# Linear attention: the low part of the transposed context rows, in halves on VectorE and GpSimd in every step

## The edit

In the 180 steps with fetched rows, the subtraction is split by features. VectorE makes the first 128 features (128 x 256 elements) of every step, and GpSimd the second 128 of every step, in the places that either had in its order. A new semaphore `half_done` counts GpSimd's halves (and is brought to JP + 3 by three of the memsets at the start); TensorE waits for both halves before the keys, and SyncE waits for both kinds before it goes on to a fetch, the new wait being ahead of the second of the four stores.

```diff
--- before.py
+++ after.py
@@ -144,6 +144,7 @@
 
         ctx_loaded = mem["first_loaded"]
         t_done, hi_done = sem("ctxT_done"), sem("ctxT_hi_done")
+        half_done, HALF_SHIFT = sem("ctxT_lo_half_done"), 3
         lo_done = [sem(f"ctxT_lo_done{i}") for i in range(2)]
         k_done, e_done, m_done, f_done = sem("key_done"), sem("key_exp_done"), sem("key_relu_done"), sem("key_feature_done")
         fhi_done, flo_done = sem("key_hi_done"), sem("key_lo_done")
@@ -238,6 +239,8 @@
                 sp.wait_ge(turned, p * JP + u * UJ - 3 * UJ)
                 to = dram["ctxT"][p * 4 + u].rearrange("(n c) m s -> c n m s", c=Q)
                 for m in range(NR):
+                    if m == 1:
+                        sp.wait_ge(half_done, p * JP + u * UJ - UJ + HALF_SHIFT)
                     if m >= 2:
                         sp.wait_ge(lo_done[m % 2], p * (JP // 2) + (u * UJ - UJ + 1 - m % 2) // 2)
                     sp.dma_start(to[:, :, m], squares[u % 2][m * Q:(m + 1) * Q].rearrange("p n c s -> p n (c s)")).then_inc(stored, 16)
@@ -276,13 +279,12 @@
             def context_low(p, j):
                 p, j = p + j // JP, j % JP
                 pool.wait_ge(hi_done, p * JP + j + 1)
-                if isinstance(p, int) and p == 1 and j == 0:
-                    pool.wait_ge(lo_done[0], JP // 2)
-                nc.gpsimd.tensor_tensor(squared(cT_lo, j), turned_rows(j), squared(cT_hi, j), ALU.subtract).then_inc(lo_done[0], 1)
+                nc.gpsimd.tensor_tensor(squared(cT_lo, j)[:, :, NR:DC * NR, :], turned_rows(j)[:, :, NR:DC * NR, :],
+                                        squared(cT_hi, j)[:, :, NR:DC * NR, :], ALU.subtract).then_inc(half_done, 1)
 
             def body(p, first, last):
                 for j in range(JP):
-                    if (j + AHEAD_T) % 2 == 0 and not (last and j + AHEAD_T >= JP) and not (first and j + AHEAD_T < JP):
+                    if not (last and j + AHEAD_T >= JP) and not (first and j + AHEAD_T < JP):
                         context_low(p, j + AHEAD_T)
                     if not (last and j + AHEAD_K >= JP):
                         row_low(p, j + AHEAD_K)
@@ -294,7 +296,7 @@
                                     base=0, pattern=[[-1, P]], channel_multiplier=1).then_inc(ident_ready, 1)
             nc.gpsimd.memset(mem["xs"][:, :, :], 0.0).then_inc(x_zeroed, 1)
             for i in range(3):
-                nc.gpsimd.memset(mem["ctx_hi"][:, i, :, D:D + 1].bitcast(F32), 1.0)
+                nc.gpsimd.memset(mem["ctx_hi"][:, i, :, D:D + 1].bitcast(F32), 1.0).then_inc(half_done, (JP + HALF_SHIFT) // 3)
                 nc.gpsimd.memset(mem["ctx_hi"][:, i, :, D + 1:GW].bitcast(F32), 0.0)
                 nc.gpsimd.memset(mem["ctx_lo"][:, i, :, D:GW].bitcast(F32), 0.0).then_inc(ones_ready, 1)
             hm = mem["head_mask"][:, :].rearrange("p (g e) -> p g e", e=HD)
@@ -341,6 +343,8 @@
                 p, j = p + j // JP, j % JP
                 J = p * JP + j
                 pe.wait_ge(lo_done[j % 2], p * (JP // 2) + j // 2 + 1)
+                if not by_hand(p, j):
+                    pe.wait_ge(half_done, p * JP + j + 1 + HALF_SHIFT)
                 if not (isinstance(p, int) and p == 0 and j < 2):
                     pe.wait_ge(f_done, J - 1)
                 for c in range(2):
@@ -602,7 +606,8 @@
                 if by_hand(p, j):
                     nc.vector.tensor_tensor(cT_lo[:, j % 2], t_view(j), cT_hi[:, j % 2], ALU.subtract).then_inc(lo_done[j % 2], 1)
                 else:
-                    nc.vector.tensor_tensor(squared(cT_lo, j), turned_rows(j), squared(cT_hi, j), ALU.subtract).then_inc(lo_done[j % 2], 1)
+                    nc.vector.tensor_tensor(squared(cT_lo, j)[:, :, 0:NR, :], turned_rows(j)[:, :, 0:NR, :],
+                                            squared(cT_hi, j)[:, :, 0:NR, :], ALU.subtract).then_inc(lo_done[j % 2], 1)
 
             def turn_squares(p, j):
                 p, j = p + j // JP, j % JP
@@ -701,7 +706,7 @@
                         spread_summary(p * 2, 0)
                     if not (last and j + 1 >= JP):
                         feature(p, j + 1)
-                    if by_hand(p, j + AHEAD_T) or (j + AHEAD_T) % 2 and not (last and j + AHEAD_T >= JP):
+                    if not (last and j + AHEAD_T >= JP):
                         context_low(p, j + AHEAD_T)
                     if not first:
                         if j == 3:
```

## What the kernel has to compute

```python
def _feature_map(x):
    return jnp.where(x > 0, x + 1.0, jnp.exp(x))
# x (32, 56, 256), kv = ctx (32, 1500, 256); 16 heads of 16 features
q = query @ Wq.T
gate = jax.nn.sigmoid(query @ Wg.T + bg)
k, v = jnp.split(kv @ Wkv.T, 2, axis=-1)
q, k = _feature_map(heads(q)), _feature_map(heads(k))
kv_summary = jnp.einsum('bhsd,bhse->bhde', k, heads(v))
k_sum = k.sum(axis=-2)
z = 1.0 / (jnp.einsum('bhld,bhd->bhl', q, k_sum)[..., None] + EPS)
out = (merge(jnp.einsum('bhld,bhde->bhle', q, kv_summary) * z) * gate) @ Wo.T
...
x = x + _L0_xattn_ref(_layernorm(x), ctx, Wq, Wg, bg, Wkv, Wo)   # the stage of this change
x = x + _L0_ffn_ref(_layernorm(x), ...)                          # 8 experts, top 2
x = x + _L1_xattn_ref(_layernorm(x), ctx, mask)                  # softmax attention
x = x + _L1_ffn_ref(_layernorm(x), w1, w2, w3)                   # quantized gated network
```

## Baseline

| | |
|---|---|
| time, median of 3 runs | 1528.15 us (1527.69 to 1529.79) |
| profiled execution: time / span | 1526.79 us / 1525.0 us |
| busy over the span: TensorE / VectorE / ScalarE / GpSimd | 1369.5 / 1246.2 / 990.7 / 697.9 us |
| busy in the 500 us from 200 to 700: TensorE / VectorE / ScalarE / GpSimd | 480.09 / 431.25 / 414.62 / 273.19 us |
| granted TensorE clock in that stretch | 1.00 |

### Its profile

The page is one execution under the profiler, slowest core; times in us unless marked ns, Lnnn a source line. Parts: engine busy times, 40 slices in busy tenths (PEclk is TensorE's granted clock), DMA queues, the critical chain, the costliest instruction groups (busy, mean ns, idle before and its releaser), DMA issues. The chain is left out here.

```text
span 1525.0 us, 35403 instructions
## 1 busy us (share of the span) xinstructions
PE 1369.5 (90%) x11119; PEld 1214.6 (80%) x11119; DVE 1246.2 (82%) x2941; ACT 990.7 (65%) x2085; POOL 697.9 (46%) x952
## 2 busy tenths in 40 slices
PE   7899999999999999999529999999987799999994
PEld 6899999999999999999419999999984455555552
DVE  5888888888888888887789999999964677777774
ACT  5788888888888888887418777777743333333231
POOL 3355555555555555554534454444423334343321
PEclk9999999999999999999659999999997999999997
DMA  8678777777787777774155767677656799898960
GB/s 175 164 210 223 217 217 209 217 204 221 213 219 205 221 203 224 205 224 140 56 183 169 234 201 243 208 224 238 195 152 169 185 256 255 249 268 247 250 181 10
DMA packets 174679, 308.17 MB, mean 202 GB/s; under 512 B 13557, under 2 KB 123469, under 8 KB 174634
## 3 DMA queue, kind: packets, MB, share of 16 engines
q1 hardware_dynamic: 165369, 292.42, 67.2%
q0 software_dynamic: 3552, 9.70, 3.1%
q10 hardware_dynamic: 5712, 5.51, 1.0%
HBM read 250.96 MB, written 56.62 MB: 202 GB/s over the span
## 5 line engine op out<-in xcount | busy, mean ns | idle before, releaser
L273 POOL TENSOR_TENSOR ctx_lo<-ctx_first,ctx_hi 125x512 fp32r<-125x512 f32 x192 | 256.1, 1334 | 156.8 <-ACT ctx_hi L513 156.8
L55 PE MATMUL ps_k<-wk_hi,cT_hi 128*128 128x256 f32 x768 | 228.9, 298 | 19.8 <-DVE cT_lo L605 10.3
L629 DVE TENSOR_TENSOR fk_lo<-fk,fk_hi 125x512 fp32r<-125x512 f32 x192 | 184.1, 959 | 63.7 <-ACT fk_hi L521 60.9
L57 PE MATMUL ps_k<-wk_hi,cT_lo 128*128 128x256 f32 x768 | 215.0, 280 | 0.0
L56 PE MATMUL ps_k<-wk_lo,cT_hi 128*128 128x256 f32 x768 | 214.9, 280 | 0.0
L281 POOL TENSOR_TENSOR cT_lo<-cT_in,cT_hi 128x512 fp32r<-128x512 f32 x90 | 120.3, 1336 | 179.3 <-ACT cT_hi L496 179.3
L1172 POOL CAST wo_hi<-wo 128x256 fp32r<-128x256 f32 x231 | 110.8, 484 | 173.5 <-PE ps_h L57 173.5
L55 PEld LDWEIGHTS ps_k<-wk_hi,cT_hi 128*128 128x128 f32 x768 | 145.4, 189 | 34.0 <-issue 27.9
L521 ACT ACTIVATE fk_hi<-fk 125x512 fp32r<-125x512 f32 x192 | 120.6, 628 | 76.8 <-DVE fk L623 76.2
L1288 ACT ACTIVATE ex_h<-ps_h,bias 128x256 f32<-128x256 f32 x231 | 110.1, 477 | 74.1 <-PE ps_h L57 68.4
L57 PEld LDWEIGHTS ps_k<-wk_hi,cT_lo 128*128 128x128 f32 x768 | 145.7, 190 | 0.0
(11 more groups left out here) (328 smaller groups left out, 4279.5 us busy)
## 6 DMA issues: line engine op xcount, KB each, us to landing
ctxT<-squares SPq DMA_DIRECT2D x240, 192.0 KB, 3.2
cT_in<-ctxT SPq DMA_DIRECT2D x60, 768.0 KB, 4.6
ctx_first<-in_ctx SPq DMA_DIRECT2D x63, 672.0 KB
wi<-in_L_ffn_Wi SPq DMA_DIRECT2D x21, 1408.0 KB, 7.3
wo<-in_L_ffn_Wo SPq DMA_DIRECT2D x21, 1408.0 KB, 9.1
cT_back<-ctxT SPq DMA_DIRECT2D x30, 768.0 KB, 5.7
ctx_second<-in_ctx SPq DMA_DIRECT2D x24, 896.0 KB
c_ctx<-in_ctx SPq DMA_DIRECT2D x24, 896.0 KB
```

Source lines behind the costliest of these rows:

```text
L55: nc.tensor.matmul(out, lhs[0], rhs[0], start=start, stop=False)
L57: return nc.tensor.matmul(out, lhs[1], rhs[0], start=False, stop=stop)
L273: nc.gpsimd.tensor_tensor(mem["ctx_lo"][:, j % 3, :, 0:D], rows(j), mem["ctx_hi"][:, j % 3, :, 0:D], ALU.subtract).then_inc(clo_done, 1)
L629: nc.vector.tensor_tensor(fk_lo[:, j % 2], fk[:, j % 2], fk_hi[:, j % 2], ALU.subtract).then_inc(flo_done, 1)
```

## On the chip

Run time went up by 1.0%.

The kernel became slower: 1543.96 us (median of 4 runs, 1541.33 to 1545.74) against 1527.92 us. The ratio is 1.0101, with a 95% interval of 1.0084 to 1.0119. The profiled execution took 1543.49 us with a span of 1541.7 us. From VectorE's feature operation of step 12 to that of step 191, start to start in the timeline, it is 647.5 us before and 665.5 us after: 18.0 us more in 179 steps, 0.10 us a step. The whole loss lies in this stage.

The account below looks back on a forecast made before the run. TensorE was taken to bound the linear attention, so only its waits could be won: 8 us from shorter pieces, less 3 us for mutual hold and later VectorE turns, from 1527.92 us to a forecast of 1523 us, range 1513 to 1537.

Parts of the forecast that it names:

- TensorE sets the pace and only its waits can be won or lost: Linear attention, roughly the first 705 us: TensorE is busy 96% of the time, so only what it waits for can be won.
- The ceiling drawn from its waits for the low part: Waits of 8.0 us behind VectorE and 6.3 us behind GpSimd, scaled to 180 steps: at most some 19 us to win.
- GpSimd's half takes about 670 ns, VectorE's 380 to 500 ns: Low-part subtraction: GpSimd's 1338 ns in even steps falls to about 670, VectorE's 949 ns in odd steps to 380 to 500.
- The low part is there 0.3 us sooner in odd steps and 0.6 us in even ones: Shorter pieces complete the low part sooner, removing a third to a half of TensorE's 14.3 us of waits: 8 us in all.
- The fixed cost of smaller pieces grows a little, off the path: VectorE's fixed cost, now paid in every step, grows a little without lying on the path that sets the time.
- The mutual hold and the later VectorE turns take 3 us back: VectorE and GpSimd hold each other up, and even steps wait for VectorE's order behind the feature operation: 3 us off the gain.
- The way to the other side, VectorE's half behind both GpSimd operations and 0.1 us more in each of 180 steps, 1546 us at the worst and 1536 us more likely: Engines collide every step, TensorE waits longer and its third wait before the keys adds to it; slower given 0.27.

## Review

### Why the prediction was wrong

**The main cause.** The change gave GpSimd a new operation in every odd step, half of the subtraction that makes the low part (`cT_lo`), directly in front of the one it had there (`ctx_lo`), and VectorE and GpSimd do not run these subtractions side by side: a VectorE one begun while GpSimd runs waits until GpSimd's operation has ended. With nothing else altered in the kernel before, one more 128x256 GpSimd operation in odd steps, on data of its own and awaited by no engine, made it slower by 0.71% (interval 0.47 to 0.94%), some 11 of the 16 us. Halves in odd steps alone, which take work from VectorE, cost 0.97%. The changed kernel with GpSimd's piece cut to a quarter, all order and waits kept, took 1525.5 us, 0.29% less than the kernel before in place of 1.01% more, though that takes work from GpSimd in even steps too. The timelines tell the hold operation by operation: 250 of the 251 VectorE subtractions that took over 0.15 us more than alone, in the kernels before and after, ended 0.53 to 0.56 us (512 elements) or 0.27 to 0.29 us (256) behind the end of the GpSimd operation. The Trainium skill, "SBUF — State Buffer", section "SBUF: two separate sides", has the rule: the port pair that the two engines share goes by an exclusive lock, so that a VectorE operation with two SBUF inputs (against a GpSimd operation that reads SBUF), or in a two-port mode, and a GpSimd operation block each other for a whole instruction. The trace agrees: the held subtractions end a constant time, to 0.03 us, behind GpSimd's, and a held pair of small operations, 1.47 us in place of 0.34 us, ended 0.02 us behind it. The operations that take an input from PSUM were not held: the feature operation (`fk`) took 653 ns on average before and after.

What the hold costs is not its sum. With the added GpSimd operation VectorE was busy 426.61 of the 500 us from 200 to 700, before 431.25, and its two large subtractions were shorter on average; but the small operations of the summary (`kvs`, 8 columns) went from 276 to 542 ns, TensorE's weight loads waited 10.9 us for the feature operation in place of 2.2 us, and its matmuls 12.7 us for VectorE's low part in place of 8.0 us. Its wait for GpSimd's low part did not grow (5.1 us, before 6.3 us). So the holds moved to places for which TensorE waits. That this is the whole way from GpSimd's operation to the time is read from these waits and not isolated by a run.

**The second cause.** A half costs VectorE 0.41 us alone, where the whole costs 0.69 us. With only this altered (odd steps in two pieces) the kernel took 0.25% more (0.11 to 0.4%). With the 0.71% that makes 0.96%, near the 1.01% measured, but the costs do not simply add: halves in odd steps alone had 0.97% without this one, and in even steps alone 0.49%, which together is more than the change.

**The third cause.** In even steps the low part now has to wait for VectorE to come to its half. In step 2 of the twelve that make a pair of batches, VectorE's half began 1.49 us after the end of the high part (`cT_hi`) on average, behind a subtraction, two transposes and the feature operation, and the low part was complete after 2.33 us, where GpSimd's whole had been after 1.65 us; TensorE's matmuls waited 7.3 us there over steps 12 to 190, and not at all before. The kernel with halves in even steps alone, in which GpSimd has nothing new to do, has the same (7.4 us). This is seen in the traces, but its share of the loss was not isolated.

**Point by point.**
- *TensorE sets the pace and only its waits can be won or lost:* right. It was idle 19.9 us in a stretch of 500 us before and 28.4 us after. The ceiling drawn from its waits for the low part (14.3 us in that stretch) looked only at the gain; the same waits had no such bound upward and grew to 22.4 us.
- *GpSimd's half takes about 670 ns, VectorE's 380 to 500 ns:* both too low where it counts. They took 825 and 598 ns on average, holds included; 0.41 us for VectorE's is its time alone.
- *The low part is there 0.3 us sooner in odd steps and 0.6 us in even ones:* this step failed, and the forecast of 1523 us with it. From the end of the high part to the complete low part it took 1.37 in place of 1.41 us in even steps, and 1.91 in place of 1.71 us in odd ones. VectorE's piece of odd steps became shorter, from 0.94 to 0.55 us, but began at 1.09 in place of 0.77 us. The prediction priced the operations and took the moment at which VectorE gets to them as nearly fixed. In steps 2 and 5 of the twelve, in which TensorE came to wait, the low part was 0.68 and 0.58 us later.
- *The fixed cost of smaller pieces grows a little, off the path:* wrong. TensorE's matmuls waited for VectorE's low part 21 times in the 500 us before and 45 times after, so VectorE's time is on the path, and two pieces in place of one cost 0.25%.
- *The mutual hold and the later VectorE turns take 3 us back:* both were seen, and mis-sized. The hold was priced for the two halves, which are released together. It acts on all of VectorE's work that meets GpSimd's run: the mean of the small summary operations went from 276 to 693 ns and that of the feature low part from 956 to 1051 ns. The net was 16 us lost and not 5 us won.
- *The way to the other side, VectorE's half behind both GpSimd operations and 0.1 us more in each of 180 steps, 1546 us at the worst and 1536 us more likely:* the size came, 18.0 us in 179 steps and 1544 us. The way was partly another: TensorE does not wait in each step but in four of twelve, and its third wait is nothing. With the third wait, and a memset of next to no length in VectorE's place, in even steps, the kernel took 0.999 of the time before (0.9981 to 1.0).

**What stays open.** In which steps the hold costs most was not settled. It is plainest in the timeline at the two small operations of the summary, held for over a microsecond in the changed kernel. With halves only in the two of twelve steps that meet it, the loss was 0.32%; with these two given back whole to VectorE in the changed kernel, 0.63% stayed. But in that kernel the small operations still took 621 ns each, so it does not say what freeing them is worth; and with GpSimd's piece cut to a quarter they took 667 ns in a kernel that was faster than the one before. Of the 0.49% of halves in even steps alone, the traces show the waits in steps 2 and 5, but no run gives their price.

### What to carry to other kernels

Before work is divided between VectorE and GpSimd, look for VectorE operations that end a constant time behind a GpSimd one; where they do, the two engines take turns for such operations. Splitting an operation into halves for both can then gain no time and still cost the fixed part twice, and the half that is given to the fuller engine comes when that engine gets to it. Price a hold by everything that the busier engine has in its order at that moment, not by the operation that is moved, and look for the steps in which the pacing engine waits: neither a mean over all steps nor the sum of the holds shows it. An idle gap of GpSimd can be worth more than the work that would fill it.

### What the runs showed of the hardware

- A GpSimd operation whose result nobody awaits, 944 ns of it in every second step, made the kernel 0.71% slower; TensorE's waits grew behind VectorE and not behind GpSimd.
- The hold takes the smallest operations in full: two operations on 8 columns, 0.34 us together, became 1.47 us and ended 0.02 us behind GpSimd's operation.
- The hold works both ways: GpSimd's subtraction of 125x512 took 1.20 us (median), and 1.63 us where it began while VectorE had a subtraction.
- GpSimd's subtraction of 256 elements a partition took 825 ns, that of 512 took 1338 ns (means, holds included); VectorE's took 0.41 and 0.69 us when alone. On both engines half of the elements cost about 60% of the time.
